# The five lower positional taps of a depthwise 5x5 convolution as products and sums on GpSimd

**Profiler page.** One profiled execution on the slowest core, in us unless ns is written; L12 is line 12 of the kernel. 1 busy time (PEld: TensorE's weight loads), 2 busy tenths in 40 slices (PEclk: granted clock), 3 DMA queues, 4 the chain that ended last, 5 costly groups with the idle time before them and its releaser, 6 DMA issues.

```text
span 255.4 us, 6539 instructions
## 1 busy us (share of the span) xinstructions
PE 227.1 (89%) x2542; PEld 143.7 (56%) x2542; DVE 183.7 (72%) x521; ACT 135.2 (53%) x338; POOL 35.8 (14%) x65
## 2 busy tenths in 40 slices
PE   7889998887699877998988997999989989998993
PEld 7757754556575565496764332445645563564572
DVE  2755343556889599369879547888888599769995
ACT  2024567823175359789636415586377447734540
POOL 2645000000100100000012715322420002000000
PEclk9889979999999999999999999999999999999998
DMA  6930000000000000000000043525114203520001
GB/s 214 420 141 1 3 0 4 0 0 3 0 0 0 1 3 0 0 4 3 3 3 1 3 120 96 140 65 118 30 38 118 56 3 71 125 77 3 24 21 62
DMA packets 8830, 12.58 MB, mean 49 GB/s; under 512 B 1632, under 2 KB 7904, under 8 KB 8544
## 3 DMA queue, kind: packets, MB, share of 16 engines
q1 hardware_dynamic: 7920, 11.11, 15.0%
q10 hardware_dynamic: 880, 1.06, 1.3%
HBM read 4.93 MB, written 1.05 MB: 23 GB/s over the span
## 4 chain that ended last, share of the span: by engine, by line
PE 50%; DVE 27%; ACT 12%; issue 6%; POOL 3%; DMA 1%; DVEq 0%; ACTq 0%; POOLq 0%
PE psum L769 6%; PE psum L562 5%; PE psum L797 4%; PE psum L815 4%; PE psum L787 3%; ACT region L1527 3%; DVE xn_pad L1281 3%; DVE smax L1287 3%; PE psum L550 2%; PE psum L697 2%; POOL small L1671 2%; DVE region L1294 2%; DVE small L914 2%; ACT region L1436 2%; DVE region L948 2%
## 5 line engine op out<-in xcount | busy, mean ns | idle before, releaser
L1595 ACT ACTIVATE region<-psum 128x512 f32<-128x512 f32 x32 | 19.0, 594 | 19.4 <-PE psum L797 19.1
L1589 ACT ACTIVATE region<-region 128x512 f32<-128x512 f32 x32 | 20.1, 629 | 16.9 <-DVE region L1294 16.9
L1287 DVE TENSOR_REDUCE smax<-psum 128x8 f32<-128x512 f32 x32 | 21.9, 684 | 7.0 <-PE psum L787 6.9
L1671 POOL TENSOR_TENSOR small<-small 128x4 f32<-128x4 f32 x8 | 8.2, 1022 | 129.0 <-DVE small L932 129.0
L797 PEld LDWEIGHTS psum<-const,region 128*128 128x128 f32 x128 | 14.0, 141 | 16.9 <-ACT region L1589 8.9
L1294 DVE TENSOR_TENSOR region<-psum,smax 128x512 f32<-128x512 f32 x32 | 22.0, 687 | 0.5
L377 PE MATMUL psum<-still 128*128 128x128 f32 x140 | 20.9, 305 | 1.0 <-POOL still L1651 1.0
L769 PE MATMUL psum<-region,w 128*32 128x512 f32 x160 | 21.6, 612 | 0.0
L797 PE MATMUL psum<-const,region 128*128 128x128 f32 x128 | 20.4, 282 | 1.1 <-ACT region L1595 1.0
L815 PE MATMUL psum<-region 128*64 128x18 f32 x512 | 20.5, 214 | 0.0
L815 PEld LDWEIGHTS psum<-region 128*64 128x64 f32 x512 | 17.4, 137 | 5.2 <-issue 5.2
(11 more groups left out here) (183 smaller groups left out, 469.6 us busy)
## 6 DMA issues: line engine op xcount, KB each, us to landing
region<-v_pad SPq DMA_DIRECT2D x60, 80.0 KB, 2.1
weight<-weight_in SPq DMA_DIRECT2D x1, 1600.0 KB, 11.5
const<-const_in SPq DMA_DIRECT2D x1, 1170.0 KB, 8.6
out<-xn_pad SPq DMA_DIRECT2D x8, 128.0 KB, 1.7
X<-x SPq DMA_DIRECT2D x3, 256.0 KB, 6.0
weight<-weight_in SPq DMA_DIRECT2D x1, 646.0 KB, 5.7
region<-xn_pad SPq DMA_DIRECT2D x6, 76.5 KB
region<-xn_pad ACTq DMA_DIRECT2D x6, 76.5 KB
```

Of the source, the lines that this page charges most:

```text
L1287: v.tensor_reduce(smax[:, w, :], src, X_AXIS, ALU.max).then_inc(smax_ready, 1)
L1589: a.activation(e3[:, u % NE, :], s_sub[:, u % NE, :], ACT.Exp, scale=HD ** -0.5).then_inc(e3_ready, 1)
L1595: a.activation(e3T[:, u % NE, :], bank(where[("e3T", u)]), ACT.Copy).then_inc(e3T_ready, 1)
```

**Old kernel.**

| what | value |
|---|---|
| median of 3 runs | 257.03 us (254.9, 257.03, 257.3) |
| profiled execution: its own time | 257.44 us |
| profiled execution: span | 255.4 us |
| PE, DVE, ACT, POOL busy | 89%, 72%, 53%, 14% of the span |
| the loop's windows 8 to 31 and the end | 179.5 to 255.4 us |

**Task.**

```python
qk = bn(einsum('bchw,oc->bohw', x, w_qk))
vv = bn(einsum('bchw,oc->bohw', x, w_v))
pp = conv5x5_depthwise(vv, w_pe, padding=2)          # positional part
pp = (pp - pe_m) * pe_g / sqrt(pe_v + eps) + pe_b
# each image is cut into 4 areas of 64 points; 8 heads of 8 channels
attn = softmax(einsum('bhdn,bhdm->bhnm', q, k) * 8 ** -0.5)
o = einsum('bhdm,bhnm->bhdn', v, attn)
out = x + bn(einsum('bchw,oc->bohw', o + pp, w_proj))
```

**Patch.** The five lower taps of each pair leave DVE. POOL computes them for both tiles of a pair together (512 columns): the first product goes into a new buffer `lower` (two halves, one for each parity of the pair), the other four products alternate between the halves of a new buffer `tap_v`, and each is then added to `lower`: five products and four sums for each pair. Behind the first two taps of pair 0 comes `values_twice(1)`, behind the third `gn_power(3, 1)`, behind the fifth all eight `shifted_input`, and so on as the list at the end of the diff says. DVE adds PE's bank, `lower` and the constant of the normalisation into `acc` in one instruction for each pair (`acc_in`, at w = 9, 17, 25 and behind the loop), and `add_pos` becomes an addition of two inputs.

```diff
+        lower = sb("lower", 2 * 2 * HW).rearrange("p (s n) -> p s n", s=2)
+        tap_v = sb("tap_v", 2 * 2 * HW).rearrange("p (s n) -> p s n", s=2)
...
-                    n = claim(pe, ("pe", j), acc_start, 2 * j + 2, "pos")
+                    n = claim(pe, ("pe", j), acc_ready, j + 1, "pos")
...
-            def tap(t, i):
...
-                v.scalar_tensor_tensor(out=a, in0=win, scalar=pe_w[:, 5 * PE_ROWS + i:5 * PE_ROWS + i + 1], in1=prev,
-                                       op0=ALU.mult, op1=ALU.add).then_inc(done_sem, 1)
+            def acc_in(j):
+
+                dve.wait_ge(pe_mm, j + 1)
+                dve.wait_ge(lower_step, (NL - 1) * (j + 1))
+                at = 2 * (j % 2)
+                v.scalar_tensor_tensor(out=acc[:, at:at + 2, :].rearrange("p s n -> p (s n)"), in0=bank(where[("pe", j)]),
+                                       scalar=bn_t[:, BNPE:BNPE + 1], in1=lower[:, j % 2, :], op0=ALU.add, op1=ALU.add)\
+                    .then_inc(acc_ready, 1)
...
-                v.scalar_tensor_tensor(out=opp[:, t % 2, :], in0=bank(where[("oT", t)], 0, HW), scalar=bn_t[:, BNPE:BNPE + 1],
-                                       in1=acc[:, t % 4, :], op0=ALU.add, op1=ALU.add).then_inc(opp_ready, 1)
+                v.tensor_tensor(opp[:, t % 2, :], bank(where[("oT", t)], 0, HW), acc[:, t % 4, :], ALU.add).then_inc(opp_ready, 1)
...
-                for jj in range(CH - 1):
-                    i = w - 8 * jj - 6 - pos_step(jj)
-                    if 0 <= i < ND:
-                        tap(2 * jj, i)
-                        tap(2 * jj + 1, i)
+                if j >= 1 and r8 == 1:
+                    acc_in(j - 1)
...
             add_pos(NP - 3)
-            taps_of_last_pair(0)
+            acc_in(CH - 1)
             normalise(NP - 2)
-            taps_of_last_pair(1)
             add_out3(NP - 4)
-            taps_of_last_pair(2)
             add_out3(NP - 3)
-            taps_of_last_pair(3)
-            taps_of_last_pair(4)
             add_pos(NP - 2)
...
+            def lower_taps(j, first, beyond):
+
+                if first == 0 and j >= 2:
+                    pool.wait_ge(acc_ready, j - 1)
+                sum_, rows = lower[:, j % 2, :], slice(2 * j, 2 * j + 2)
+                for i in range(first, beyond):
+                    dy, dx = LOWER_TAPS[i]
+                    n = (NL - 1) * j + i - 1
+                    if i and n >= 2:
+                        pool.wait_ge(lower_step, n - 1)
+                    to = tap_v[:, n % 2, :] if i else sum_
+                    g_.tensor_scalar(to.rearrange("p (t y x) -> p t y x", t=2, y=W), v_pad[:, rows, dy:dy + W, dx:dx + W],
+                                     pe_w[:, 5 * PE_ROWS + i:5 * PE_ROWS + i + 1], None, ALU.mult).then_inc(tap_made, 1)
+                    if i:
+                        pool.wait_ge(tap_made, NL * j + i + 1)
+                        if n:
+                            pool.wait_ge(lower_step, n)
+                        g_.tensor_tensor(sum_, sum_, to, ALU.add).then_inc(lower_step, 1)
+
             values_twice(0)
-            for t in range(NG):
-                shifted_input(t)
+            lower_taps(0, 0, 2)
             values_twice(1)
+            lower_taps(0, 2, 3)
             gn_power(3, 1)
-            for t in range(NG, NP):
+            lower_taps(0, 3, NL)
+            for t in range(NP):
                 shifted_input(t)
             values_twice(2)
+            lower_taps(1, 0, NL)
+            lower_taps(2, 0, 3)
             values_twice(3)
+            lower_taps(2, 3, NL)
+            lower_taps(3, 0, NL)
```

More of the change, by code:

```diff
@@ L69 @@
 HG = 4
-DVE_TAPS = [(dy, dx) for dy in range(PE_ROWS, 5) for dx in range(5)]
-ND = len(DVE_TAPS)
+LOWER_TAPS = [(dy, dx) for dy in range(PE_ROWS, 5) for dx in range(5)]
+NL = len(LOWER_TAPS)
 def level_step(jj, s):
@@ L303, in program @@
                  "amax_ready arec_ready att_ready cw_mm mix_ready y1out_mm  "
-                 "parts_mm parts_ready het_mm q3_mm q3_ready kv3_mm k3_ready km_ready kms_ready v3_ready twice_ready va_mm va_ready pe_mm acc_start acc_step "
+                 "parts_mm parts_ready het_mm q3_mm q3_ready kv3_mm k3_ready km_ready kms_ready v3_ready twice_ready va_mm va_ready pe_mm acc_ready tap_made lower_step "
                  "s_mm smax_ready ssub_ready e3_ready e3T_mm e3T_ready o_mm orec_ready ob_ready oT_mm opp_ready "
@@ L314, in program @@
          amax_ready, arec_ready, att_ready, cw_mm, mix_ready, y1out_mm,
-         parts_mm, parts_ready, het_mm, q3_mm, q3_ready, kv3_mm, k3_ready, km_ready, kms_ready, v3_ready, twice_ready, va_mm, va_ready, pe_mm, acc_start, acc_step,
+         parts_mm, parts_ready, het_mm, q3_mm, q3_ready, kv3_mm, k3_ready, km_ready, kms_ready, v3_ready, twice_ready, va_mm, va_ready, pe_mm, acc_ready, tap_made, lower_step,
          s_mm, smax_ready, ssub_ready, e3_ready, e3T_mm, e3T_ready, o_mm, orec_ready, ob_ready, oT_mm, opp_ready,
@@ L1311, in add_pos @@
                 dve.wait_ge(oT_mm, t + 1)
-                dve.wait_ge(acc_step, (ND - 1) * 2 * (t // 2 + 1) - 1 + t % 2)
+                dve.wait_ge(acc_ready, t // 2 + 1)
                 if t >= 2:
                     dve.wait_ge(y3out_mm, t - 1)
-                v.scalar_tensor_tensor(out=opp[:, t % 2, :], in0=bank(where[("oT", t)], 0, HW), scalar=bn_t[:, BNPE:BNPE + 1],
-                                       in1=acc[:, t % 4, :], op0=ALU.add, op1=ALU.add).then_inc(opp_ready, 1)
+                v.tensor_tensor(opp[:, t % 2, :], bank(where[("oT", t)], 0, HW), acc[:, t % 4, :], ALU.add).then_inc(opp_ready, 1)
             def add_out3(t):
@@ L1382, in _ @@
                         gn_apply(3, t3, xn3[:, t3, :])
-            def taps_of_last_pair(i):
-                tap(NP - 2, i)
-                tap(NP - 1, i)
             add_pos(NP - 3)
-            taps_of_last_pair(0)
+            acc_in(CH - 1)
             normalise(NP - 2)
-            taps_of_last_pair(1)
             add_out3(NP - 4)
-            taps_of_last_pair(2)
             add_out3(NP - 3)
-            taps_of_last_pair(3)
-            taps_of_last_pair(4)
             add_pos(NP - 2)
```

**Forecast.** PE bounds the full stretches, the round DVE, ACT, PE the three waiting ones. Gains reached 0.85, 1.56, then 2.11 us; 0.36 at the end made 2.47, taken as 2.5 from 257.03: 254.5 us, range 253.3 to 257.6.

**Outcome.** Change in run time: -0.9%.

| what | before | changed |
|---|---|---|
| median of 20 runs each | 256.55 us | 254.34 us |
| ratio, changed to before | | 0.991, 95% interval 0.989 to 0.994 |
| profiled execution, span | 255.4 us | 250.3 us |
| first scores of the fourth block | 158.77 us | 155.83 us |

The account below looks back on a forecast made before the run.

Parts of the forecast that it names:

- Where the gain can arise: Fourth block: only windows 8 to 11, 16 to 19, 24 to 27 and the end can gain; PE-bound stretches stay at 12.4 us.
- DVE's list: From window 8: removing a pair of taps saves 0.66 us; `acc_in` in windows 9, 17 and 25 saves 0.19 us.
- Windows 8 to 11: Fourth block's first waiting stretch: subtraction 10, and with it the next scores, come 0.85 us earlier.
- Rival 3: Ahead of window 8: four normalisations each wait out a POOL instruction of some 1.3 us; 259.0 us, chance 0.03.
- Windows 16 to 19 and 24 to 27: Second and third waiting stretches: PE itself becomes late next, so they shrink by about 0.7 and 0.55 us.
- The wait of 0.6 us that I expected ahead of `probs_T(25)`: In windows 24 to 27: PE shows a new wait of some 0.6 us before `probs_T(25)`.
- The end: After the last scores: `normalise(7)` starts 0.06 us behind PE, as taps and `add_pos(6)` no longer precede it; gain 0.36 us.
- POOL's prices: On POOL at 512 columns: product 1.55 us, sum 1.1, wait on its own result 0.08, a later tap 2.73.
- the slack at window 17: Pair 1's sums end on POOL at 203.2 us, DVE asks for them at 205.6: 2.4 us to spare.
- Rivals 1 and 2: POOL's sums reach DVE a little late, 256.8 us, chance 0.13; or far too late, 260 or 270 us, chance 0.08.
- The chances: Whole run: forecast's 0.70 split at about 1% into 0.38 faster, 0.32 within; in all 0.38 faster, 0.51 within, 0.11 slower.

Follow-up runs that it names:

- x1: Changed kernel with all five lower taps of pair 0 ahead of the second `values_twice` and POOL waiting for the four normalisations: ratio 0.989 to the kernel before, median 254.36 us.
- x2: Changed kernel with only pair 0's last two products beside the normalisations, their sums after both: windows 8 to 11 took 9.35 us in one execution.
- x3: Changed kernel with pair 0's products made before the power and its last two sums beside the normalisations: windows 8 to 11 took 10.48 us in one execution.
- x5: Changed kernel with pair 1's last two taps held until tile 4's scores are written: windows 16 to 19 took 13.89 us in one execution.
- x4: Changed kernel without lower taps on POOL, their buffer zeroed once, POOL waiting for the normalisations: ratio 0.987 to the kernel before.
- x6: Kernel before with all taps kept on DVE, POOL adding the changed kernel's products and sums into unread buffers: ratio 1.006 to the kernel before.

**Why the prediction came out nearly right, point by point.**

**Where the gain can arise.** Right. Only the three waiting stretches and the end shrank; the full ones did not change by a hundredth.

**DVE's list.** Right in kind. `acc_in` took 0.74 in place of 0.68 us, 0.66 from start to start (181.29 to 181.95), so it saved 0.13 in place of 0.19.

**Windows 8 to 11: 0.85 forecast, 0.50 measured.** This is the step that failed. I priced the normalisations beside POOL at 0.14 us more each, 0.6 together and hidden under DVE's 0.75 us of idle time, from a row beside a one-input instruction, and expected holding only where DVE's instruction has two SBUF tensors. They took 3.03 us in place of 1.68: the one beside the sum took 1.46 us, those beside products 0.64, 0.77 and 0.40. x1 gave back 0.29 us, and x2 shows that products alone would have cost nothing; x3, with two of them held, took 0.84 more. The remaining 0.06 is what `acc_in` took more than its row. Rival 3 described this mechanism, with chance 0.03 for four held instructions; one was held, and it cost 0.3 us, not 4.5.

The trace of before had this case, and I overlooked it. POOL's first instruction of L1690, with two SBUF inputs, runs from 18.05 to 18.51 us. A normalisation starts 0.02 us ahead of it:

```profile
18.03 0.62 DVE L948 TENSOR_SCALAR region<-X,small 128x256 f32<-128x256 f32 x1
```

It took 0.62 us in place of 0.41 and ended 0.14 us behind POOL's instruction, just as later beside the sum (0.15). Had I carried that to a sum of 1.1 us, a held normalisation would have come out at some 1.25 us, an estimate from these two rows, and the idle time of 0.75 us would not have covered it together with the others' 0.6.

**The rule of the ports.** The Trainium skill (SBUF — State Buffer, section SBUF: two separate sides) calls the shared pair an exclusive lock, held for a whole instruction by the one that starts first, where VectorE's instruction is in a 2-port mode or has two SBUF inputs. Beside sums the trace agrees on the length: 1.52 and 1.50 us, each to the end of a sum. It does not on the order: the held normalisation was the one that started first, by 0.09 us in x3 and 0.02 in the changed kernel. Beside products it differs: 0.77 us at most beside instructions of 1.6. The measurement decides. Which mode the normalisation, with its one SBUF input, ran in, no run shows.

**Windows 16 to 19 and 24 to 27: 0.71 and 0.55 forecast, 0.71 and 0.56 measured.** Right in the reasons: PE's wait ahead of the next scores, 0.51 and 0.36 us before, is gone in both. That the sizes came out to a hundredth is partly luck. `acc_in` saved 0.13 in place of 0.19 us in each, and without the wait the scores start 0.06 us ahead of the end of the matmuls before them (208.44 against 207.44 + 1.06), where I let them start at that end; the two errors cancel. The wait of 0.6 us that I expected ahead of `probs_T(25)` stands in PE's timeline with 0.71, but it is not new, as I called it: it was 0.77 before.

```profile
227.89 0.63 PE L799 MATMUL psum<-const,region 128*128 128x128 f32 x4 [0.71 <-ACT region L1574]
```

**The end: 0.36 forecast, 0.39 measured.** Right; `normalise(7)` starts 0.05 us behind PE's last `values3` (243.83 + 1.11):

```profile
244.99 0.36 DVE L1295 RECIPROCAL orec<-psum 128x32 f32<-128x32 f32 x1 [0.63 <-PE psum L817]
```

**POOL's prices.** The page's groups of the changed kernel:

```profile
L1716 POOL TENSOR_SCALAR tap_v<-v_pad,small 128x512 f32<-128x512 f32 x16 | 25.4, 1588 | 0.0
...
L1722 POOL TENSOR_TENSOR lower<-lower,tap_v 128x512 f32<-128x512 f32 x16 | 20.4, 1276 | 1.3
```

A product took 1.59 us (1.55 taken), a sum 1.28 (1.1 taken, between 0.71 and 1.47), a wait on its own result 0.08 (156.56 + 1.60 to 158.24 in the first taps). A tap was 2.92 in place of 2.73 us, and the slack at window 17 was 1.8 in place of 2.4. The estimate of 1.12 us for the sum from the figure of the Trainium skill (GPSIMD Engine Reference, section 3.1) was 12% low.

**Rivals 1 and 2.** They did not happen, and their arithmetic was too mild if x5's one execution is typical: there a lateness of 2.7 us cost 4.1. The point at which the change would have turned slower was then nearer than I put it.

**The whole.** 254.34 against 254.5 us is nearer than the working deserves. The forecast took 2.5 from 257.03, the median of three runs of the kernel before; over 20 runs that median was 256.55, and the gain was 2.2. The two errors, 0.5 and 0.3 us, partly cancel, and the changed kernel's own median moved by 1.6 us from one set to the next. The sum of the stretches, 2.16 against 2.47 us, is the fairer measure: 0.3 us too much, all of it in windows 8 to 11.

**The chances.** At 0.9% (interval 0.6% to 1.1%) the result can't be told from the bound of 1% at which the forecast's chance was split.

**What to carry to other kernels.**

Cut the block at the instruction that all the others wait for in turn (here the scores, which need four free banks), and count an engine's savings only in the stretches where the full engine idles. Here 1.8 of the 2.2 us came from three of the five pairs of tap instructions in each of three pairs, 0.4 from the end, and nothing from the rest. When work moves to POOL, look which instructions with SBUF inputs the other engine runs at that very place, and look in the trace of before for any such pair, small ones too. Keeping POOL's two-input sums clear of DVE's normalisations gave back 0.3 us by one reordered list. What stands between a maximum and its subtraction could here stand one window later, which was worth 1.1 us more.

**What the runs showed of the hardware that was not expected.**

- An instruction on DVE with a single SBUF tensor as input (128 x 256, to SBUF, 0.41 us alone) was held to some 0.15 us behind the end of a POOL addition of two SBUF tensors (512 columns, 1.27 us): 1.5 us, twice in a row in x3. Beside a POOL product with one SBUF tensor it took at most 0.77 (changed kernel). Beside a POOL power with two SBUF inputs of 10 columns, 1.96 us long, it kept its 0.41.
- POOL's 20 products and 16 sums of 512 columns, 52 us in all, left DVE's instructions that read PSUM and one SBUF tensor at their length (x1 and x4 agree within 0.01 us in every stretch from window 8 to window 27).
- Behind 3.3 us of idle time PE's granted clock was 0.50 for 3 us (x5). In x6 it fell behind a wait of 0.72 us and stayed at 0.50 for 6.8 us.
